# Last pair's aggregate and projection in whole float32, zero products in TensorE's waits, staged first loads, and a new order at both ends

### What does this kernel compute?

```python
# layer 0: attention-weighted diffusion, three hops
Xw = X @ Wv + bv
sj, si = Xw @ aw[:d, 0], Xw @ aw[d:, 0]
e = leaky_relu(sj[:, None, :] + si[:, :, None] + ab[0], negative_slope=0.2)
alpha = A * exp(e)
transition = alpha / (sum(alpha, axis=-1, keepdims=True) + 1e-12)
H, Xk = 0, X
for k in range(3):
    H = H + Xk @ Wk[k] + bk[k]
    Xk = einsum('bij,bjd->bid', transition, Xk)
x = layernorm(X + relu(H))
# layer 1: aggregate with the adjacency, then project
agg = einsum('bnm,bmf->bnf', A, x)
out = layernorm(x + einsum('bnf,fo->bno', agg, w))
```

### What was edited?

It computes the last pair's aggregate and projection as whole float32 products, with no split of `y`, of the adjacency or of the aggregate; each block of the aggregate is copied out once by ScalarE. It puts eight zero products ahead of the score weights and four ahead of the last aggregate. The first loads on SyncE's queue wait for earlier ones, and the load of `Wk[0]` is issued behind ScalarE's first copy. A third pair's scores are spread by TensorE. `res2`, `moments2`, `rstd2` and `offset2` get two buffers. The order changes: at the start the bias product, the split of `w`, the copy of V1 for pair 1, the aggregate of pair 0; in each step GpSimd's `norm1` goes ahead of `at_lo`; at the end the second statistics of pair 29 and GpSimd's `norm2` of it go behind the last pair's first normalisation, and the projection of pair 30 behind the last aggregates.

```diff
-        BY_PE = 2
+        BY_PE = 3
-        last_agg = [ps_h[:].rearrange("p b (n i) -> p b n i", n=2), ps_v[:].rearrange("p b (n i) -> p b n i", n=2)]
+        last_agg = [[ps_h[:, 0, 0:P], ps_v[:, 0, 0:P]], [ps_y[:, 0, 0:P], ps_y[:, 1, 0:P]]]
+        def spread_by_pe(k):
+            return ps_agg[:, k % C, k // C]
...
             load_xt(0)
             load_Wk(2)
+            sp.wait_ge(xt_loaded[0], DMA)
             load_Wk(1)
             load_xt(1)
+            sp.wait_ge(Wk_loaded[2], DMA)
             load_adjs(0)
+            sp.wait_ge(Wk_loaded[1], DMA)
             load_xt(2)
             load_xt(3)
+            sp.wait_ge(xt_loaded[1], DMA)
+            sp.dma_start(w_sb[:], w.rearrange("(c p) n -> p c n", p=P)).then_inc(w_loaded, DMA)
+            load_adjs(1)
             load_nodes(0)
-            load_adjs(1)
-            sp.dma_start(w_sb[:], w.rearrange("(c p) n -> p c n", p=P)).then_inc(w_loaded, DMA)
...
# ScalarE
+            def last_aggregate(b, c):
+                act.wait_ge(last_agg_done, C * b + c + 1)
+                act.activation(last_agg_sb[:, b, c], last_agg[b][c], ACT.Copy).then_inc(last_agg_ready, 1)
...
                     exponentials(k + 1)
+                    if k == 0:
+                        xt_hi(4)
+                if k == 1:
+                    v1_hi(1)
                 if there(k - 1):
                     normalise1(k - 1)
...
-                if there(k) and k > 0:
+                if there(k) and k > 1:
                     v1_hi(k)
...
-                at_hi(k)
+                if k < LAST:
+                    at_hi(k)
...
             xt_hi(0)
+            act.dma_start(Wk_sb[:, 0], Wk[0].rearrange("(c p) n -> p c n", p=P)).then_inc(Wk_loaded[0], DMA)
...
             xt_hi(1)
+            scores_of(0)
+            v2_hi(0)
             act.wait_ge(Wk_loaded[0], DMA)
             act.activation(WX_hi[:, :, 0], Wk_sb[:, 0], ACT.Copy).then_inc(WX_hi_ready, 1)
-            scores_of(0)
-            v2_hi(0)
...
# VectorE
                 if there(k - 2):
                     residual2(k - 2)
+                if there(k - 2) and k < LAST:
                     statistics2(k - 2, 0)
...
-            last_residual1(0)
-            last_statistics1(0)
-            last_residual1(1)
-            last_moments1(0)
+            for b in range(PER):
+                last_residual1(b)
+                last_statistics1(b)
+                last_moments1(b)
             aggregate_rest(LAST - 1)
-            last_statistics1(1)
+            last_normalise1(0)
             aggregate_lo(LAST - 1)
-            last_moments1(1)
+            last_normalise1(1)
             for b in range(PER):
-                last_normalise1(b)
-            for b in range(PER):
-                last_y_lo(b)
-            for b in range(PER):
-                last_aggregate_rest(b)
-                last_aggregate_lo(b)
+                statistics2(LAST - 2, b)
+            moments2_of(LAST - 2)
             residual2(LAST - 1)
...
# GpSimd
                 if there(k - 1):
+                    norm1(k - 1)
                     at_lo(k - 1)
-                    norm1(k - 1)
...
# TensorE
+                pe.wait_ge(last_y_ready, b + 1)
                 for c in range(C):
+                    pe.matmul(last_agg[b][c], y[LAST % 2][:, b, c * P:(c + 1) * P],
+                              adjs_sb[LAST % 3][:, AT + b * P:AT + (b + 1) * P], start=True, stop=True,
+                              skip_group_check=True).then_inc(last_agg_done, 1)
...
+                    pe.wait_ge(last_agg_ready, C * b + c + 1)
+                    last = pe.matmul(last_out[b], last_agg_sb[:, b, c], w_sb[:, c], start=c == 0, stop=c == C - 1,
+                                     skip_group_check=True)
...
+            def keep_warm(to, times):
+                for n in range(times):
+                    pe.matmul(to, zeros[:, 0:P], zeros[:], start=True, stop=True, skip_group_check=True)
...
+                if k == 2:
+                    aggregate(0)
...
                 if k == 0:
+                    spread_scores(2)
                     hop2_and_scores(3)
...
-                if there(k - 1):
+                if there(k - 1) and k > 1:
                     aggregate(k - 1)
...
+            keep_warm(ps_v[:].rearrange("p b d -> p (b d)"), 8)
             score_weights()
...
             spread_scores(0)
+            sum_of_biases()
             hop1(0, [1])
...
-            project(LAST - 1)
+            keep_warm(ps_t[:].rearrange("p b i -> p (b i)"), 4)
             for b in range(PER):
                 last_aggregate(b)
+            project(LAST - 1)
             for b in range(PER):
                 last_project(b)
```

More of the change, by code:

```diff
@@ L74, in resnorm_graph_kernel @@
         agg_rest = sb("agg_rest", [P, C, PER, P])
-        last_agg_hi, last_agg_lo = sb("last_agg_hi", [P, PER, C, P], F32R), sb("last_agg_lo", [P, PER, C, P], F32R)
-        last_agg_rest = sb("last_agg_rest", [P, PER, C, P])
+        last_agg_sb = sb("last_agg_sb", [P, PER, C, P])
         last_res2 = sb("last_res2", [P, PER, D])
@@ L92, in resnorm_graph_kernel @@
         y = [sb(f"y{s}", [P, PER, D]) for s in range(2)]
-        res2 = sb("res2", [P, PER, D])
+        res2 = [sb(f"res2_{s}", [P, PER, D]) for s in range(2)]
         out_sb = [sb(f"out_sb{s}", [P, PER, D]) for s in range(2)]
         stats1, stats2 = sb("stats1", [P, PER, 6]), sb("stats2", [P, PER, 6])
-        moments1, moments2 = sb("moments1", [P, PER, 2]), sb("moments2", [P, PER, 2])
+        moments1, moments2 = sb("moments1", [P, PER, 2]), [sb(f"moments2_{s}", [P, PER, 2]) for s in range(2)]
         var1, var2 = sb("var1", [P, PER]), sb("var2", [P, PER])
         negmean1, negmean2 = sb("negmean1", [P, PER]), sb("negmean2", [P, PER])
-        rstd1, rstd2 = sb("rstd1", [P, PER]), sb("rstd2", [P, PER])
-        offset1, offset2 = sb("offset1", [P, PER]), sb("offset2", [P, PER])
+        rstd1, rstd2 = sb("rstd1", [P, PER]), [sb(f"rstd2_{s}", [P, PER]) for s in range(2)]
+        offset1, offset2 = sb("offset1", [P, PER]), [sb(f"offset2_{s}", [P, PER]) for s in range(2)]
         ps_h = ps("ps_h", [P, PER, D])
@@ L147, in resnorm_graph_kernel @@
         WX_ready = sem("WX_ready")
+        w_hi_ready = sem("w_hi_ready")
         w_ready = sem("w_ready")
@@ L213, in resnorm_graph_kernel @@
         last_y_ready = sem("last_y_ready")
-        last_y_hi_ready = sem("last_y_hi_ready")
-        last_y_lo_ready = sem("last_y_lo_ready")
         last_agg_done = sem("last_agg_done")
-        last_agg_hi_ready = sem("last_agg_hi_ready")
-        last_agg_rest_ready = sem("last_agg_rest_ready")
-        last_agg_lo_ready = sem("last_agg_lo_ready")
+        last_agg_ready = sem("last_agg_ready")
         last_out_done = sem("last_out_done")
@@ L333, in _ @@
             act.dma_start(bk_sb[:], bk).then_inc(bk_loaded, DMA)
-            act.dma_start(Wk_sb[:, 0], Wk[0].rearrange("(c p) n -> p c n", p=P)).then_inc(Wk_loaded[0], DMA)
             def begin_h(k):
@@ L376, in leaky_of @@
                 for b in range(PER):
-                    sj = ps_agg[:, k, 0, b] if k < BY_PE else spread[k % 3][:, :, b]
+                    sj = spread_by_pe(k)[:, b] if k < BY_PE else spread[k % 3][:, :, b]
                     last = act.activation(leaky[:, b], sj, ACT.Prelu, bias=scores[k % 3][:, 1, b:b + 1],
@@ L422, in late_normalise2 @@
                 for b in range(PER):
-                    last = act.activation(out_sb[k % 2][:, b], res2[:, b], ACT.Identity, bias=offset2[:, b:b + 1],
-                                          scale=rstd2[:, b:b + 1])
+                    last = act.activation(out_sb[k % 2][:, b], res2[k % 2][:, b], ACT.Identity,
+                                          bias=offset2[k % 2][:, b:b + 1], scale=rstd2[k % 2][:, b:b + 1])
                 last.then_inc(late_out_ready, 1)
[L427 to L433, removed]
+            def last_aggregate(b, c):
+                act.wait_ge(last_agg_done, C * b + c + 1)
+                act.activation(last_agg_sb[:, b, c], last_agg[b][c], ACT.Copy).then_inc(last_agg_ready, 1)
             def step(k):
@@ L480, in _ @@
             v2_hi(2)
-            xt_hi(4)
             for k in range(PAIRS):
@@ L484, in _ @@
             aggregate_hi(LAST - 1)
-            late_normalise2(LAST - 2)
             for b in range(PER):
-                last_y_hi(b)
-            for b in range(PER):
-                last_aggregate_hi(b)
-            late_normalise2(LAST - 1)
+                for c in range(C):
+                    last_aggregate(b, c)
+            for k in range(LAST - 2, LAST):
+                late_normalise2(k)
             act.wait_ge(last_out_ready, PER)
@@ L588, in residual2 @@
             def residual2(k):
[L589 to L593, removed]
+                if k > 1:
+                    dve.wait_ge(out_ready, k - 1)
                 dve.wait_ge(out_done, k + 1)
```

(53 more changed lines are left out.)

### What does the profiler show before the change?

One profiled execution on the slowest core, in us unless ns is written; L12 is line 12 of the kernel. 1 busy time (PEld: TensorE's weight loads), 2 busy tenths in 40 slices (PEclk: granted clock), 3 DMA queues, 4 the chain that ended last, 5 costly groups with the idle time before them and its releaser, 6 DMA issues.

```text
span 298.6 us, 6754 instructions
## 1 busy us (share of the span) xinstructions
PE 279.3 (94%) x2259; PEld 275.1 (92%) x2259; DVE 225.9 (76%) x665; ACT 215.0 (72%) x519; POOL 212.0 (71%) x417
## 2 busy tenths in 40 slices
PE   3988699999999999999999999999999999999961
PEld 3978699999999999999999999999999999989861
DVE  3436577777798787788788777787878878887775
ACT  2575687877777778787777778788777777766431
POOL 1154538887877888798877787888787788676733
PEclk9999799999999999999999999999999999999978
DMA  6857236577465759638457347487553333432101
GB/s 184 308 42 223 76 82 163 137 159 137 120 127 155 138 158 151 162 133 143 103 174 118 144 148 160 137 158 155 149 126 111 77 114 125 123 126 71 37 36 70
DMA packets 28905, 39.28 MB, mean 132 GB/s; under 512 B 7235, under 2 KB 12614, under 8 KB 28870
## 3 DMA queue, kind: packets, MB, share of 16 engines
q1 hardware_dynamic: 27888, 38.18, 51.9%
q10 hardware_dynamic: 982, 0.66, 0.7%
HBM read 30.42 MB, written 8.42 MB: 130 GB/s over the span
## 4 chain that ended last, share of the span: by engine, by line
PE 26%; POOL 22%; DVE 19%; ACT 15%; DMA 7%; issue 7%; SPq 1%; POOLq 0%; ACTq 0%; DVEq 0%
ACT y L407 8%; PE ps_v L835 7%; DMA spread<-sj_rows_dram 6%; DVE stats L600 5%; PE ps_h L835 5%; PE ps_y L835 5%; DVE res L595 5%; POOL rstd L759 5%; POOL rstd L750 4%; POOL AT_parts L780 4%; PE ps_out L835 4%; DVE V_lo L556 4%; ACT V_hi L400 4%; PE ps_agg L927 2%; DVE V_lo L551 2%
## 5 line engine op out<-in xcount | busy, mean ns | idle before, releaser
L774 POOL TENSOR_TENSOR XT_lo<-xt,XT_hi 128x512 fp32r<-128x512 f32 x31 | 40.1, 1295 | 15.3 <-ACT XT_hi L350 15.3
L787 POOL TENSOR_TENSOR y_lo<-y,y_hi 128x512 fp32r<-128x512 f32 x31 | 40.5, 1306 | 12.8 <-ACT y_hi L413 11.9
L551 DVE TENSOR_TENSOR V_lo<-ps_v,V_hi 128x512 fp32r<-128x512 f32 x32 | 22.1, 691 | 34.0 <-ACT V_hi L400 34.0
L417 ACT ACTIVATE agg_hi<-ps_agg 128x512 fp32r<-128x512 f32 x31 | 18.5, 598 | 33.9 <-PE ps_agg L929 33.9
L835 PE MATMUL ps_y<-WY_hi,XT_hi 128*128 128x258 f32 x128 | 39.5, 309 | 1.1 <-DVE V_lo L556 1.1
L835 PE MATMUL ps_v<-WX_hi,XT_hi 128*128 128x256 f32 x128 | 38.4, 300 | 0.0
L835 PE MATMUL ps_out<-w_hi,agg_hi 128*128 128x256 f32 x124 | 35.3, 285 | 2.3 <-DVE agg_lo L566 2.3
L835 PE MATMUL ps_y<-WY_lo,XT_hi 128*128 128x258 f32 x128 | 36.7, 287 | 0.0
L835 PE MATMUL ps_y<-WY_hi,XT_lo 128*128 128x258 f32 x128 | 36.7, 287 | 0.0
L835 PE MATMUL ps_v<-WX_lo,XT_hi 128*128 128x256 f32 x128 | 36.6, 286 | 0.0
L835 PE MATMUL ps_v<-WX_hi,XT_lo 128*128 128x256 f32 x128 | 36.6, 286 | 0.0
(11 more groups left out here) (151 smaller groups left out, 1059.0 us busy)
## 6 DMA issues: line engine op xcount, KB each, us to landing
xt<-xt_dram SPq DMA_DIRECT2D x32, 256.0 KB, 5.7
adjs<-adjs_dram SPq DMA_DIRECT2D x32, 256.0 KB, 3.3
nodes<-nodes_dram SPq DMA_DIRECT2D x32, 256.0 KB, 3.6
out_dram<-out_sb SPq DMA_DIRECT2D x31, 256.0 KB, 2.4
spread<-sj_rows_dram SPq DMA_DIRECT2D x30, 128.0 KB, 4.1
Wk_sb<-Wk_dram SPq DMA_DIRECT2D x2, 256.0 KB, 5.5
sj_rows_dram<-scores SPq DMA_DIRECT2D x30, 1.0 KB, 4.6
WvT_sb<-WvT_dram ACTq DMA_DIRECT2D x1, 256.0 KB, 3.6
```

The costliest lines, as they stand in the source:

```text
L417: act.activation(agg_hi[:], ps_agg[:, :, :, 0], ACT.Copy).then_inc(agg_hi_ready, 1)
L551: dve.tensor_tensor(V1_lo[:], ps_v[:], V1_hi[:].bitcast(F32), ALU.subtract).then_inc(v1_lo_ready, 1)
L774: pool.tensor_tensor(XT_lo[k % 6][:].rearrange("p c b i -> p (c b i)"), xt_sb[k % 4][:], XT_hi[k % 6][:].rearrange("p c b i -> p (c b i)") ...
L787: pool.tensor_tensor(y_lo[:], y[k % 2][:], y_hi[:].bitcast(F32), ALU.subtract).then_inc(y_lo_ready, 1)
```

### How fast was the old version?

| | |
|---|---|
| median of 3 runs | 301.12 us |
| the profiled execution's own time | 300.44 us |
| its span in the trace | 298.6 us |
| busy: TensorE, VectorE, ScalarE, GpSimd | 94%, 76%, 72%, 71% of the span |
| TensorE, from 0 to 8 us | busy 2.98 us of weight loads, 3.50 us of products |
| TensorE, from 40 to 280 us | busy 239.19 of 240 us |
| TensorE, from 289.4 us to the end at 298.6 us | busy 2.16 us |

### What was expected?

TensorE was taken to bound the middle, so only the ends could gain: 4.5 us at the start (1.5, 1 and 2) and 2.5 us at the end, together 7 us, from 301.1 to 294.1 us, range 290.8 to 297.6.

### Faster or slower?

Run time went down by 3.0%.

The changed kernel takes 291.93 us (median of 4 runs, 291.30 to 292.71), the kernel before 301.16 us in the same comparison. The ratio is 0.9697 with a 95% interval of 0.9647 to 0.9747: faster by about 3%, or 9.2 us. The span of its profiled execution is 289.5 us, against 298.6 us.

The account below looks back on a forecast made before the run.

Parts of the forecast that it names:

- Nothing changes in the middle: From 40 to 280 us TensorE is busy 239.19 of 240 us and nothing it computes there changes, so no gain.
- The opening: Start: eight zero products bring the first products to 2.4 GHz, perhaps 1.5 us; the bias product moves behind them, about 1 us.
- The wait for the third pair's scores: 18 to 40 us: scores from TensorE, earlier V1 copy and later first aggregate take back about half the loss, 2 us.
- The serialised loads as the way to slower: Start: loads land some 5 us late, TensorE waits, its clock falls; float32 uses up the end's gain: 304 us; slower 0.04.
- The end: Last normalisation no longer waits for pair 29's statistics, splits go: residual of pair 30 near 288.7, not 291.14; about 2.5 us.

### Why was the prediction right in direction and short in size?

Seven us were forecast and 9.1 came between the two spans. The two ends gained 10.3 us, 3.3 more than forecast, and the middle, put at nothing, gave 1.2 of that back; that loss was not in the forecast, and it was luck that it brought the total nearer to it.

**Nothing changes in the middle: held but for 1.2 us.** The kernel before spent 8.28 us on most pairs, and so does the changed one. From the first projection to the last propagation the changed kernel lost 1.2 us (242.64 us against 241.45), in short waits of single pairs; the same stretch took 241.81 us without the zero products at the start and 243.01 with all loads at once, and what sets it is open.

**The opening, forecast at 1.5 us for the zero products and 1 us for the bias product: the sum held, its parts did not.** The score products of the third pair begin at 14.67 us and not at 17.65, 3.0 us sooner. Without the zero products they begin at 17.00 us, so the zero products are worth 2.3 of the 3.0 us and all else, the bias product included, 0.7: the bias product still stands in TensorE's way, for 0.62 us, only later. The first twelve hi/lo products took 1.73 us and not 2.88, since the eight zero products had brought TensorE to its 2.4 GHz level; without them the group took 2.79 us again, the first projection began 2.3 us later, and the ratio to the kernel before was 0.9772 against 0.9697. The Trainium skill, page "TensorE: Matmul & The Clock Gate", section "Part 1: The HAM clock gate", states that the engine's own activity releases the higher of two clock levels; the trace agrees, with 2.79 us without the zero products and 1.73 us behind them.

**The wait for the third pair's scores, "about half of that, 2 us": the step that failed.** Between the scores of pair 2 and the first projection the kernel gained 4.5 us, not 2. The prediction counted TensorE's idle time and then kept half of it as unrecoverable, on the ground that the adjacency parts of pair 0 and the spread of pair 3 come later. Neither made TensorE wait: from 18 to 35 us its longest wait is 0.5 us and the granted clock 1.00. And it gave the half-paced products no price of their own. Here is that stretch, before and then after (busy us and instructions of PE, PEld, DVE, ACT, POOL, then the granted clock, the DMA share and GB/s):

```profile
17.65:39.58 21.93, 17.76 (x127) 16.98 (x127) 12.22 (x36) 14.47 (x38) 10.34 (x15) 0.92 0.60 139
```

```profile
14.67:32.07 17.40, 16.08 (x128) 15.30 (x128) 12.35 (x35) 14.34 (x37) 9.47 (x15) 1.00 0.62 129
```

TensorE's idle time fell from 4.17 to 1.32 us, which is 2.85 of the 4.53 us, and its products, as good as the same number, took the other 1.68 us less. The longest wait of the kernel before in this stretch, and two steps of its chain:

```profile
PE ps_h L835 <- DVE V_lo L551: 2.1, 1, 2.1
```

```profile
30.79 0.48 ACT V_hi L400
...
35.00 2.37 PE ps_v L835 x12
```

TensorE stood 2.1 us ahead of a propagation that needed pair 1's V1. Its copy on ScalarE stood behind scores whose transfer landed at 28.4 us and behind a normalisation; in the changed kernel it starts at 24.36 us. 1.2 us after TensorE resumed, its products fell to half pace, so that a group of twelve took 2.37 us and not 1.44. With the third pair's scores sent through memory again a wait of 2.1 us came back, but not the fall: the first projection began at 34.36 us against 32.07 and the ratio was 0.9755 against 0.9697. With the old places of the V1 copy and of the first aggregate as well, the ratio was 0.9821, and in the profiled execution, a long one, TensorE waited 3.2 us, the clock fell and the first projection began at 37.84 us. So the waits cost what they last, and a fall of the clock came on top in some cases; what decides that is open.

**The serialised loads as the way to slower: wrong side.** The prediction saw only the danger that they land late. With all loads issued at once the ratio to the kernel before was 0.9769 against 0.9697, about 2.2 us longer. In the profiled execution of that variant the inputs landed 0.3 us later and TensorE lost its clock from 8.9 to 15.7 us, in spite of the zero products. What tipped it is open.

**The end, forecast at 2.5 us with the residual of pair 30 "near 288.7": held.** From the last propagation to the end it gained 2.8 us. One us came because the last pair's normalisation no longer waits for the second statistics of pair 29: VectorE forms the last pair's first residual 0.7 us after the last propagation began, not 1.7, and the first y is ready 4.0 us after it, not 5.0. The timelines have these two steps, before and then after, where the last propagation begins at 281.03 and at 274.71 us:

```profile
282.74 0.39 DVE L613 SCALAR_TENSOR_TENSOR res<-ps_y,nodes 128x256 f32<-128x256 f32 x1
...
285.62 0.38 DVE L628 TENSOR_SCALAR y<-res,moments,rstd 128x256 f32<-128x256 f32 x1
```

```profile
275.44 0.41 DVE L613 SCALAR_TENSOR_TENSOR res<-ps_y,nodes 128x256 f32<-128x256 f32 x1
...
278.30 0.40 DVE L628 TENSOR_SCALAR y<-res,moments,rstd 128x256 f32<-128x256 f32 x1
```

1.9 us came between that y and the residual of pair 30, where the splits and the half clock used to be. How much of the 1.9 us is owed to float32, to the order and to the clock is not settled: the variant with splits in the new order was 0.8 us longer by the middle of its interval, and the variant without the four zero products showed the clock at 0.50 and 1.2 us more in its trace but the same time (292.07 us).

**Main cause.** 7.5 of the 9.1 us between the spans were gained before the first projection, which began at 32.07 us and not at 39.58: TensorE runs its opening at 2.4 GHz, and the first two steps no longer hold it up behind a transfer through memory and a copy placed late on ScalarE. Taking out the zero products, sending the third pair's scores through memory and issuing the loads at once cost, each alone, 2.3, 1.7 and 2.2 us by their ratios to the kernel before, and 2.3, 2.3 and 3.3 us at the first projection in the profiled executions; the latter add up to more than 7.5, so the parts overlap.

### What carries over to other kernels?

Where one engine is busy throughout the middle, look at its idle time at both ends, and price each wait together with the clock that may fall behind it: in the kernel before, the products of the first steps took 1.7 us longer beside the idle time, while in one variant a wait of 2.1 us cost nothing further. Ask of each copy on a helper engine what stands ahead of it in that engine's order; one copy behind a wait for a transfer held TensorE up although its own data were there. A float32 product needs no splits, so in a tail that is a chain from engine to engine it can replace three quicker products without lengthening the path.

### What did the runs show of the hardware?

- A short wait can be enough for the clock, or not. TensorE fell to 0.50 after 1.7 us of idling at the end (without the four zero products), and kept 1.00 behind a wait of 2.1 us ahead of pair 1's propagation (with the third pair's scores through memory). The length of the wait alone did not decide.
- The granted-clock column says 1.00 for 8 to 13 us of the kernel before, though twelve products took 2.88 us there and 1.44 us later. At the start the pace of the products is the surer sign.
- Two whole float32 products of 256 columns on 128 rows in the changed kernel's end started 0.86 us ahead of the next pair of them (281.66 to 282.52 us), 0.43 us each; one fp32r product of that size takes 0.12 us from start to start. A set of three fp32r products is thus a little quicker on TensorE than one float32 product. The Trainium skill, page "FP8 and Floating Point Precision", section "TensorE Precision Notes", states that true float32 makes four passes through the array; the trace agrees, with a factor of 3.6.
- VectorE's last normalisation took 0.82 us beside a GpSimd subtraction in the kernel before, and 0.40 us in the changed kernel, where that subtraction is gone. The timeline of the kernel before, then of the changed one:

```profile
286.65 0.74 POOL L780 TENSOR_TENSOR AT_parts<-adjs,AT_parts 128x256 fp32r<-128x256 f32 x1
286.71 0.82 DVE L628 TENSOR_SCALAR y<-res,moments,rstd 128x256 f32<-128x256 f32 x1 [0.71 <-POOL rstd L795]
```

```profile
279.23 0.40 DVE L628 TENSOR_SCALAR y<-res,moments,rstd 128x256 f32<-128x256 f32 x1
```

The Trainium skill, page "SBUF — State Buffer", section "SBUF: two separate sides", states that the two engines share a pair of ports, and that where an instruction of VectorE needs it one of them holds the pair for a whole instruction while the other waits. The trace agrees in part: 0.42 us were added, less than the 0.68 us that the GpSimd instruction still had to run. With the subtraction put back in the new order, a normalisation of the last pair took 0.97 us beside that subtraction of 0.72 us. No run tried whether the ports are the cause.
